# The first attention product kept in SBUF, output weights transposed from SBUF, and expert down weights gathered unstaged

### What is the reference?

```python
xn = _layernorm(x)                       # (x - mean) / sqrt(var + 1e-5)
qkv = xn @ w_qkv.T + b_qkv               # w_qkv [6144, 2048]
q, k, v = split(qkv, 3)
attn = softmax(q @ k.T / sqrt(2048)) @ v @ w_out.T + b_out   # one head of 2048
h = rmsnorm(xn) * rms_weight
p = softmax(h @ router_w)                # 8 experts, the two best, weights renormalised
moe = sum over the two best experts e: w_e * ((silu(h @ w_gate[e]) * (h @ w_up[e])) @ w_down[e])
shared = (silu(h @ sw_gate) * (h @ sw_up)) @ sw_down
out = x + attn + moe + shared            # all fp32
```

### Which lines change?

- A is evacuated into four SBUF buffers `Au` (64 KB of each partition) and used there as the left operand of blocks 16 to 31; `A_d`, its stores and its loads are gone.
- Layernorm's buffers move out of that place: two x buffers instead of three, the scaled tile written over x, one `htb` instead of two; its tiles run in blocks 4 to 15 by a table.
- The operand buffers `lu` are two instead of three.
- The output weights are cast by DMA straight into four SBUF row buffers `wrs` and transposed from there into `rga`; `wout_d` is gone.
- `wd_d` and the 14 staging pieces are gone; each expert's down weights are gathered from the fp32 input and cast on the way, with the indices of the gate weights. The rows of a half are now 4 of the 8 contraction steps, so the down product runs over k outside and the four banks inside, and `hb` is written interleaved to match.

```diff
+LN_AT = {4: (0,), 5: (1,), 6: (2, 3), 7: (4,), 8: (5, 6), 9: (7,), 10: (8, 9), 11: (10,), 12: (11, 12),
+         13: (13,), 14: (14,), 15: (15,)}
-    wd_rows = d_wd.rearrange("e p h j d -> (e p h) (j d)")
+    wd_rows = i_wd.rearrange("e (p h j) d -> (e p h) (j d)", p=128, h=2)
...
+        Au = [at(f"Au{i}", 64 + 16 * i, [128, 8192], BF16) for i in range(4)]
-        lu = [at(f"lu{i}", o, [128, 8192], BF16) for i, o in enumerate((128, 144, 164))]
+        lu = [at(f"lu{i}", o, [128, 8192], BF16) for i, o in enumerate((128, 144))]
+        wrs = [at(f"wrs{i}", 164 + 4 * i, [128, D], BF16) for i in range(4)]
-        xch = [at(f"xch{i}", 64 + 8 * i, [128, D], F32) for i in range(3)]
-        t1b = [at(f"t1b{i}", 88 + 8 * i, [128, D], F32) for i in range(2)]
+        xch = [at(f"xch{i}", 164 + 8 * i, [128, D], F32) for i in range(2)]
...
-                L = lu[q % 3] if b < 48 else xT[q - 12]
+                L = lu[q % 2] if b < 16 or 32 <= b < 48 else Au[q - 4] if b < 32 else xT[q - 12]
...
             def down(i):
                 te.wait_ge(s_hT, i + 1)
                 for c in range(4):
-                    if c % 2 == 0:
-                        if i == 0:
-                            te.wait_ge(s_ldd[c // 2], 16)
-                        elif i >= TS:
-                            te.wait_ge(s_ldd[c // 2], 16 * (i - TS + 2))
...
-                    for k in range(8):
-                        o = (c // 2) * 8192 + k * 1024 + (c % 2) * 512
+                for k in range(8):
+                    if k % 4 == 0:
+                        if i == 0:
+                            te.wait_ge(s_ldd[k // 4], 32)
+                        elif i >= TS:
+                            te.wait_ge(s_ldd[k // 4], 64 + 16 * (i - TS))
+                    for c in range(4):
+                        o = k * D + c * 512
                         last = te.matmul(bank(psB, c), hT[i % 2][:, k * 128:(k + 1) * 128], dn[:, o:o + 512],
                                          start=(k == 0), stop=(k == 7))
-                    last.then_inc(s_dmm, 1)
+                        if k == 3 and c == 3:
+                            last.then_inc(s_dh, 1)
+                        elif k == 7:
+                            last.then_inc(s_dmm, 1)
...
+                if b < 16:
+                    k = (b // 4) * 4 + m
+                    ve.tensor_copy(Au[b % 4][:, k * 512:(k + 1) * 512], ps).then_inc(s_evD, 1)
...
-                ve.tensor_mul(hb[i % 2][:, n * 512:(n + 1) * 512], sil[:, n * 512:(n + 1) * 512],
-                              bank(psA, 2 + n)).then_inc(s_h, 1)
+                ve.tensor_mul(v3(hb[i % 2], 8)[:, :, n * 64:(n + 1) * 64].rearrange("p j q -> p q j"),
+                              sil[:, n * 512:(n + 1) * 512].rearrange("p (q j) -> p q j", j=8),
+                              bank(psA, 2 + n).rearrange("p (q j) -> p q j", j=8)).then_inc(s_h, 1)
...
+            def load_wout(g):
+                if g == 0:
+                    gp.wait_ge(s_xn, 16)
+                    gp.wait_ge(s_ht, 16)
+                else:
+                    gp.wait_ge(s_WO[g - 1], 64)
+                for t in range(4 * g, 4 * g + 4):
+                    gp.dma_start(out=wrs[t % 4][:, :], in_=i_wout[t * 128:(t + 1) * 128, :]
+                                 ).then_inc(s_wr4[t % 4], 16)
...
-                if b in (13, 14, 16, 20):
-                    u = {13: 0, 14: 1, 16: 2, 20: 3}[b]
-                    load_a(4 + u, u)
-                if 9 <= b < 13:
-                    r = b - 9
-                    gp.dma_start(out=d_wout[512 * r:512 * (r + 1), :].rearrange("(a b) c -> b a c", b=2),
-                                 in_=i_wout[512 * r:512 * (r + 1), :].rearrange("(a b) c -> b a c", b=2)
-                                 ).then_inc(s_wc[r], 16)
...
-                if b in STAGE_B:
-                    stage_piece(*pieces[nst])
-                    nst += 1
+                if b in (16, 22, 26, 30):
+                    load_wout({16: 0, 22: 1, 26: 2, 30: 3}[b])
...
             def dn_half(i, h):
-                gp.wait_ge(s_dmm, 4 * (i - 1) + 2 * h + 2)
+                gp.wait_ge(s_dh, i) if h == 0 else gp.wait_ge(s_dmm, 4 * i)
...
                     gp.indirect_dma_start(out=dn[:, h * 8192:(h + 1) * 8192], out_offset=None, in_=wd_rows,
-                                          in_offset=bass.IndirectOffsetOnAxis(ap=didx[:, k:k + 1], axis=0),
-                                          bounds_check=top_d, oob_is_err=False).then_inc(s_ldd[h], 16)
+                                          in_offset=bass.IndirectOffsetOnAxis(ap=gidx[:, k:k + 1], axis=0),
+                                          bounds_check=top_u, oob_is_err=False).then_inc(s_ldd[h], 16)
...
             for t in range(NT):
+                if t < 2:
+                    sp.wait_ge(s_mm, 4 * (2 + t))
+                else:
+                    sp.wait_ge(s_xn, t - 1)
+                    sp.wait_ge(s_ht, t - 1)
+                sp.dma_start(out=xch[t % 2][:, :], in_=i_x[t * 128:(t + 1) * 128, :]).then_inc(s_x[t % 2], 16)
                 if t >= 1:
+                    ln_store(t - 1)
+                if t == 14:
+                    xn_group(0)
+            xn_group(1)
+            ln_store(15)
+            xn_group(2)
             xn_group(3)
...
+                sp.wait_ge(s_wr4[t % 4], 16 * (t // 4 + 1))
+                if t % 4 == 0:
+                    sp.wait_ge(s_mm, 4 * (20 + t))
                 sp.dma_start_transpose(v3(rga[t // 4], 16)[:, :, (t % 4) * 128:(t % 4 + 1) * 128],
-                                       d_wout[t * 128:(t + 1) * 128, :]).then_inc(s_WO[t // 4], 16)
+                                       wrs[t % 4][:, :]).then_inc(s_WO[t // 4], 16)
```

More of the change, by code:

```diff
@@ L32, with l_need @@
 NBK = 64
-STAGE_B = (33, 35, 37, 39, 41, 43, 45, 49, 51, 53, 55, 57, 58, 59)
+LN_AT = {4: (0,), 5: (1,), 6: (2, 3), 7: (4,), 8: (5, 6), 9: (7,), 10: (8, 9), 11: (10,), 12: (11, 12),
+         13: (13,), 14: (14,), 15: (15,)}
 def st_need(b):
-    return 16 * (b // 3 + 1)
+    return 16 * ((b - 16) // 3 + 1)
+def l_need(q):
+    return 16 * {1: 1, 2: 1, 3: 2, 8: 2, 9: 3, 10: 3, 11: 4}[q]
 def dve_evacs(b, m):
@@ L94, in build_nc @@
         s_R = [S(f"wk_in{i}") for i in range(4)]
-        s_L = [S(f"lu_in{i}") for i in range(3)]
+        s_L = [S(f"lu_in{i}") for i in range(2)]
         s_X = [S(f"xnT_in{i}") for i in range(4)]
         s_WO = [S(f"woT_in{i}") for i in range(4)]
-        s_wc = [S(f"wout_cast{i}") for i in range(4)]
+        s_wr4 = [S(f"wout_in{i}") for i in range(4)]
         s_mm = S("block_mm")
@@ L108, in build_nc @@
         s_bb = S("bias_cast")
-        s_x = [S(f"x_in{i}") for i in range(3)]
+        s_x = [S(f"x_in{i}") for i in range(2)]
         s_v2 = S("var_done")
@@ L116, in build_nc @@
         s_xo = [S(f"xn_out{i}") for i in range(2)]
-        s_ho = [S(f"ht_out{i}") for i in range(2)]
+        s_ho = S("ht_out")
+        s_kf = S("iota_in")
         s_wr = S("router_in")
@@ L128, in build_nc @@
         s_bo = S("bo_out")
-        s_sg = [S(f"expert_staged{i}") for i in range(NE)]
         s_bi = S("bias_in")
@@ L145, in build_nc @@
         s_uh = S("up_half")
+        s_dh = S("down_half")
         s_ld = [S(f"chunk_in{c}") for c in range(4)]
@@ L167, in build_nc @@
         vv = at("vv", 64, [128, 16 * D], BF16)
-        lu = [at(f"lu{i}", o, [128, 8192], BF16) for i, o in enumerate((128, 144, 164))]
+        lu = [at(f"lu{i}", o, [128, 8192], BF16) for i, o in enumerate((128, 144))]
+        wrs = [at(f"wrs{i}", 164 + 4 * i, [128, D], BF16) for i in range(4)]
         ev = [at(f"ev{i}", 180 + 4 * i, [128, 2048], BF16) for i in range(3)]
-        xch = [at(f"xch{i}", 64 + 8 * i, [128, D], F32) for i in range(3)]
-        t1b = [at(f"t1b{i}", 88 + 8 * i, [128, D], F32) for i in range(2)]
-        xnb = [at(f"xnb{i}", 104 + 4 * i, [128, D], BF16) for i in range(2)]
-        htb = [at(f"htb{i}", 112 + 4 * i, [128, D], BF16) for i in range(2)]
-        wrow = at("wrow", 120, [128, D], F32)
+        xch = [at(f"xch{i}", 164 + 8 * i, [128, D], F32) for i in range(2)]
+        xnb = [at(f"xnb{i}", 180 + 4 * i, [128, D], BF16) for i in range(2)]
+        htb = at("htb", 188, [128, D], BF16)
+        wrow = at("wrow", 192, [128, D], F32)
         dn = at("dn", 128, [128, 8 * D], BF16)
@@ L198, in small @@
             return nc.alloc_sbuf_tensor_at(n, sh, dt, offset=o)
-        gidx = small("p", "gidx", [128, 4 * NS], I32)
-        didx = small("p", "didx", [128, 2 * NS], I32)
+        gidx = small("p", "gidx", [128, 2 * NS], I32)
         sidx = small("p", "sidx", [128, NS], I32)
@@ L260, in build_nc @@
         it = small("r", "it", [128, NS], F32)
-        rw = [small("r", f"rw{i}", [128, NS], F32) for i in range(4)]
-        rd = [small("r", f"rd{i}", [128, NS], F32) for i in range(2)]
+        rw = [small("r", f"rw{i}", [128, NS], F32) for i in range(2)]
         eq = small("r", "eq", [128, NS], F32)
@@ L290, in _ @@
```

(149 more changed lines are left out.)

21 lines of the change are left out of this document (1 added, 20 removed).

### What does the profiler show before the change?

One profiled execution on the slowest core, in us unless ns is written; L12 is line 12 of the kernel. 1 busy time (PEld: TensorE's weight loads), 2 busy tenths in 40 slices (PEclk: granted clock), 3 DMA queues, 4 the chain that ended last, 5 costly groups with the idle time before them and its releaser, 6 DMA issues.

```text
span 3172.9 us, 32169 instructions; the slowest of 8 cores (3103.2 to 3172.9 us)
## 1 busy us (share of the span) xinstructions
PE 2595.5 (82%) x12655; PEld 1184.6 (37%) x12891; DVE 655.9 (21%) x1046; ACT 301.2 (9%) x346; POOL 416.3 (13%) x402
## 2 busy tenths in 40 slices
PE   5599027999795997999957688696886979899999
PEld 2245003444342443444423233243342434344444
DVE  0344001111200111121111111121111111344445
ACT  0344002101000000011100000000000101000000
POOL 1000000000400000000012222131221312111101
PEclk8799558999897998999978899898998989999999
DMA  9888999628999879222397967859768682877777
GB/s 136 208 218 167 96 104 232 119 60 127 98 111 190 134 121 162 69 74 81 92 144 143 205 138 184 158 157 189 186 163 160 167 203 87 267 234 219 227 230 216
DMA packets 427171, 497.69 MB, mean 157 GB/s; under 512 B 294144, under 2 KB 351632, under 8 KB 409616
## 3 DMA queue, kind: packets, MB, share of 16 engines
q0 software_dynamic: 136368, 247.23, 43.2%
q1 hardware_dynamic: 244096, 140.38, 24.1%
q10 hardware_dynamic: 46560, 108.02, 10.0%
HBM read 1113.45 MB, written 162.57 MB: 402 GB/s over the span
## 4 chain that ended last, share of the span: by engine, by line
PE 69%; DMA 17%; SPq 10%; another core or an unknown queue 2%; issue 2%; ACT 0%; DVEq 0%; DVE 0%; POOL 0%; ACTq 0%; POOLq 0%
PE psA L383 21%; PE psA L348 11%; PE psB L348 11%; DMA gu<-w_up,gidx 10%; PE psB L404 10%; PE psB L439 7%; PE psA L425 6%; SPq L1052 6%; DMA gu<-w_up 2%; DMA gu<-sw_up 1%; DMA gu<-w_gate,gidx 1%; DMA dn<-wd_d,didx 1%; DMA wT<-W_d 1%; DMA xch<-x 1%
## 5 line engine op out<-in xcount | busy, mean ns | idle before, releaser
L383 PE MATMUL psA<-gu,tokT 128*128 128x512 bf16 x3463 | 823.1, 398 | 235.3 <-DMA gu<-w_up,gidx 98.8
L383 PEld LDWEIGHTS psA<-gu,tokT 128*128 128x128 bf16 x3520 | 353.0, 102 | 681.7 <-issue 316.7
L404 PE MATMUL psB<-dn,hT 128*128 128x512 bf16 x1706 | 390.5, 382 | 32.9 <-DMA dn<-w_down 17.6
L678 DVE TENSOR_TENSOR hb<-sil,psA 128x512 bf16<-128x512 bf16 x110 | 70.7, 684 | 1031.6 <-PE psA L383 1031.6
L404 PEld LDWEIGHTS psB<-dn,hT 128*128 128x128 bf16 x1760 | 172.9, 98 | 241.9 <-issue 37.3
L348 PE MATMUL psA<-xT,lu 128*128 128x512 bf16 x502 | 115.9, 391 | 140.2 <-DMA lu<-A_d 137.3
L439 PE MATMUL psB<-vv,PT 128*128 128x512 bf16 x1005 | 222.5, 379 | 1.0
L425 PE MATMUL psA<-xT,tokT 128*128 128x512 bf16 x1003 | 222.4, 380 | 1.1
L686 DVE COPY yb<-psB 128x512 f32<-128x512 f32 x220 | 152.2, 692 | 233.6 <-PE psB L404 230.5
L819 ACT ACTIVATE sil<-psA 128x512 bf16<-128x512 f32 x110 | 59.7, 595 | 1327.5 <-PE psA L383 1327.5
L439 PEld LDWEIGHTS psB<-vv,PT 128*128 128x128 bf16 x1024 | 100.2, 98 | 120.8
(11 more groups left out here) (150 smaller groups left out, 1450.0 us busy)
## 6 DMA issues: line engine op xcount, KB each, us to landing
y_d<-yb ACTq DMA_DIRECT2D x78, 512.0 KB
wd_d<-w_down POOLq DMA_DIRECT2D x14, 2048.0 KB, 35.1
xch<-x SPq DMA_DIRECT2D x16, 1024.0 KB, 15.0
ysh_d<-yb ACTq DMA_DIRECT2D x32, 512.0 KB
pre<-x SPq DMA_DIRECT2D x16, 1024.0 KB, 4.8
ysh<-ysh_d SPq DMA_DIRECT2D x16, 1024.0 KB, 9.9
out<-pre ACTq DMA_DIRECT2D x64, 256.0 KB, 10.6
lu<-w_qkv POOLq DMA_DIRECT2D x7, 2048.0 KB, 37.8
```

The costliest lines, as they stand in the source:

```text
L383: last = te.matmul(bank(psA, 2 * part + n), tokT[i % 3][:, k * 128:(k + 1) * 128], gu[:, o:o + 512], start=(k == 0), stop=(k == 15))
L404: last = te.matmul(bank(psB, c), hT[i % 2][:, k * 128:(k + 1) * 128], dn[:, o:o + 512], start=(k == 0), stop=(k == 7))
L678: ve.tensor_mul(hb[i % 2][:, n * 512:(n + 1) * 512], sil[:, n * 512:(n + 1) * 512], bank(psA, 2 + n)).then_inc(s_h, 1)
```

### How long did it take before?

| | |
|---|---|
| time, median of 3 runs | 3185.75 us (3168.06 to 3188.6) |
| profiled execution | 3174.93 us |
| its span, slowest core (core 2) | 3172.9 us |
| mean granted TensorE clock, core 2 | 0.911 |
| TensorE matmul busy | 2595.5 us (82%) |
| VectorE / ScalarE / GpSimd busy | 655.9 / 301.2 / 416.3 us |
| moved by the core's DMA engines | 497.69 MB |
| TensorE busy from 300 to 500 us | 50.6 us of 200 |
| TensorE busy from 1500 to 2500 us (routed experts) | 791.3 us of 1000 |
| an x tile's load, issue to landing, median | 15.0 us |

### What happened to the run time?

Run time went down by 3.8%.

The changed kernel took 3076.76 us (median of 4 runs), the kernel before 3187.18 us. The ratio is 0.9622, with a 95% interval of 0.9542 to 0.9702: 3.8% faster, about 110 us by the two medians.

The account below looks back on a forecast made before the run. With operands in SBUF, projection blocks and feed-forward tiles were taken as TensorE-bound, so only its waits change: 137 - 30 + 25 + 20 - 50, about 100 us less, giving 3085 us; range 3020 to 3150 us.

Parts of the forecast that it names:

- The wait before block 16: Block 16's 137.3 us wait for the first product to return from DRAM, claimed removed by keeping that product in SBUF.
- The transposes' own delay: At block 16, waiting for transposes of the normalised tokens, estimated 30 us more because the last tile is normalised in block 15.
- The evacuation behind the layernorm: The small evacuation's 37.8 us behind normalisation in VectorE's order, claimed to shrink by 25 with normalisation beginning at block 4.
- The wait for W: TensorE's 37.9 us wait for the product W, claimed to shrink by 20 us without the staging of expert weights.
- The fp32 gathers: Down weights of seven gathered experts arriving as fp32, 4 MB a half instead of 2, claimed about 50 us more.
- the price of an expert: In each gathered expert's down product, first half nearly in time and second about 9 us late, so 9 us each.

### Why was the prediction right, and where its reason was not?

The prediction was 3085 us, 100 us less; measured were 3076.76 us and 110 less. The sum held, but its largest term was put down to the wrong part of the change, and that the total came so close is partly luck. Read in the same terms on core 2, the removed and added waits come to 127 us less, not 102: the transposes cost 25 us less than allowed, the wait for W gave 18 more, and the gathers cost 18 more. All of TensorE's waits together fell by 127.5 us (561.9 to 434.4), but the span only by 107.3. The other 20 us hold a term that the prediction put at nothing: the down matmuls run slower behind the new waits, 393 ns each instead of 382, about 19 us in all.

**The wait before block 16.** The prediction took the 137.3 us for the price of sending the first product through DRAM, with the casts of the output weights as an aside. The size was right: on core 2 block 16 starts 146.2 us earlier, and the wait for the product is gone. The reason is the step that failed: block 16 did not wait for the round trip. The cause is the casts of the output weights through DRAM that were issued in blocks 9 to 12, and their removal from there is the main cause of the measured gain. With those casts alone put back, and the product still in SBUF, the changed kernel took 0.9975 of the time before (0.9907 to 1.0043), and TensorE waited 113.7 us for the tokens' transposes instead. With the casts moved to later blocks in the old kernel, and the product still through DRAM, block 16 started at 304.3 us, against 310.4 in the changed kernel, without any wait for the product; that run lost the gain later, as transposes of the output weights then ran into the casts (107.5 us). With the product in DRAM or in SBUF block 16 started at nearly the same time: at 456.6 and 444.3 us with the casts in blocks 9 to 12 over two groups of rows, at 361.7 and 364.0 with them there over 128 groups, at 304.3 and 310.4 with none there. What the product in SBUF is worth shows behind that start: with the casts in blocks 9 to 12, blocks 16 to 31 took 239.7 us instead of 258.5 (two groups, median of the eight cores) and 238.4 instead of 259.8 (128 groups). That is some 20 us, with the other edits to these blocks, and not 137. In the changed kernel itself only 4.6 of them are seen on core 2, where block 18 waits 20.6 us for the transposes.

**Why the casts cost so much.** They were laid out over two groups of rows. With 128 groups, and nothing else changed, the old kernel took 3111.45 us (a single time) against 3195.79 to 3228.15, and four transposes issued in 47.8 us instead of 118.9. With two groups the casts landed after 105 to 166 us (medians of a few casts each, in three runs), in one stretch with the engines only half busy, and a transpose's packet took 388 ns beside them and 29 ns without. The Trainium skill's page DMA: Bandwidth & Descriptors, under "Why a DMA increments its semaphore by 16 and not by 1", would have such a cast run on 2 of the 16 engines. That the transposes stand behind the casts on just those engines is argued from this, not shown engine by engine. Layout is not all of it: in the changed kernel block 16 starts at 444.3 us with the casts over two groups, at 364.0 over 128, at 310.4 without them. Some 80 us are the layout and some 54 the traffic in the layernorm's stretch.

**The transposes' own delay.** The prediction allowed 30 us more of waiting for the tokens' transposes, because the last token tile is normalised as late as block 15; it was 4.6 us (22.3 to 26.9). Free of the casts four transposes issue in 14.7 us instead of 118.9, so the late tile cost little.

**The evacuation behind the layernorm.** Forecast 25 us less, measured 24.7 (37.8 to 13.1) on core 2. That it fits so well is luck of the core: over the eight the wait was 16.2 to 39.9 us before and 9.5 to 13.1 after, with a median gain of 17.6. Neither the later start of the layernorm nor the casts' removal does it alone: with the casts put back in the changed kernel the wait was 29.5 to 35.4 us, with the casts moved in the old kernel 19.3 to 39.4.

**The wait for W.** Forecast 20 us less, measured 37.9: all of it. The staging caused it; with the staging put back alone the wait was 36.7 us.

**The fp32 gathers.** Forecast about 50 us more, measured 68.1 in waits (12.4 to 80.5), and 57 us in the length of the feed-forward part by the run that staged the weights again. The mechanism was as told: at expert 1 the first half came 2.3 us late and the second 9.0. The step that was too small is the price of an expert: the forecast took 9 us, the measured 80.5 us are 11.5 for each of seven. The price left out is the slower product behind the wait: at expert 1 the granted clock was 0.70 there against 1.00, and all down matmuls took 411.2 us, against 391.9 with the weights staged again. That the whole still comes to 57 us is because the gate and up products went the other way: with the weights staged again they waited 20 us more for their weights (242.1 against 222.1) and ran 15 us longer (848.7 against 833.5). Why they do is open.

**The two halves of the change against each other.** Leaving out the staging gave the projections some 34 us, of 43 by which they end earlier, and cost the feed-forward part 57. By the intervals (0.9622 with 0.9542 to 0.9702, and with staging 0.9501 with 0.9394 to 0.9608) no difference is certain. What stays open is the 17 us by which the feed-forward part, with the weights staged again, is still longer than before; the new order of the down product and the slower write of the gated product were not taken back by themselves. The waits for weights do not hold the 17 us (269.9 us, 262.6 before), and the down matmuls are no slower (381 ns each, 382 before); the gate and up matmuls take 402 ns each, against 398.

### What carries over to other kernels?

A wait is named after the transfer that came last, not after what made it late: look at what else the queues and engines held when it was issued, and move that alone before paying for a rebuild. Try a DRAM to DRAM transfer with another slowest dimension on both sides (128 groups of rows instead of 2 were worth some 95 us here, nearly the whole gain of the change), and look at the DMA share while it runs: a long landing beside a low share suggests that few engines work. A wait for weights in the middle of a product can cost more than its length: the matmuls behind it ran at a lower granted clock here. Staging a weight once and gathering it in half the bytes is not free, and neither is leaving it out: count both stretches.

### What did the hardware show that was not expected?

Transfers that leave half of the DMA engines' time unused can still hold others up: with three casts outstanding the queue of the casts held 33.8% of the engines' time and the stores beside them 15.1%, and a load of 2048 KB that was issued behind the casts took 151.3 us to land, against 22.6 us (median) for such loads in the changed kernel.

The interleaved write of the gated product costs VectorE 2540 ns each, against 684 ns for the contiguous one, with the same 128x512 operands. From the page of the changed kernel:

```profile
L696 DVE TENSOR_TENSOR hb<-sil,psA 128x512 bf16<-128x512 bf16 x110 | 258.9, 2540 | 954.9 <-PE psA L388 954.9
```

No wait of TensorE names it: VectorE still stood idle for TensorE 954.9 us ahead of these instructions, and ScalarE's one wait for this write is 19.8 us before and after.
